# Graph network and mixture of experts on one core: the beginning, the end and the handover between the two stages in another order

## The edit

Beginning: the first group's rows come in two loads of two graphs, one issued by SyncE and one by ScalarE; adjacency is loaded by ScalarE. The first group's layernorm, its roots (power -0.5 on GpSimd), layer a with its high and low part, and layer b go in two halves with banks of their own. Filler matmuls between layers go from 4 to 2 and from 3 to 1. Layer a of group 1 stands within step 0, behind layer d's first two chunks. The low part of A is made later, and so are the parts of the gate weights.

Handover (the last step of the graph stage): on TensorE the gate's logits and layer e's last chunk stand ahead of the first expert transposes, and the turning of layer e ahead of the first hidden layer. ScalarE and VectorE follow: the u_t copy ahead of xe's high part, the first half of the routing ahead of xe's low part, the second behind it.

End: the last two blocks are finished and stored tile by tile instead of in pairs. GpSimd's drains stand behind blocks 6, 11 and 16 instead of 7 and 14.

```diff
+        HALF = W // 2
+        first_a = [(slice(0, HALF), ps_a, a_half_done, ax_half_h_set, ax_half_l_set),
+                   (slice(HALF, W), ps_d[0], a_done, ax_h_set, ax_l_set)]
+        def parts(n):
+            if n < NB - 2:
+                return [slice(2 * h, 2 * h + 2) for h in halves(n)]
+            return [slice(t, t + 1) for t in range(TILES[n])]
+        def parts_before(n):
+            return sum(len(parts(m)) for m in range(n))
+        def load_x_half(eng, half):
+            j = 2 * half
+            src = x_rows[j * P:(j + 2) * P, :].rearrange("(b n) d -> n b d", b=2)
+            eng.dma_start(xin[0][:, j:j + 2, :], src).then_inc(x_half_in[half], 16)
...
 # SyncE
-            load_x(0)
-            sp.dma_start(adj_sb[:, :], adj).then_inc(adj_in, 16)
+            load_x_half(sp, 0)
             sp.dma_start(gw1[:, :], gnn_w1).then_inc(gw1_in, 16)
             load_x(1)
...
 # GpSimd
+            def power1_half():
+                pool.wait_ge(ve1_half_set, 1)
+                nc.gpsimd.tensor_tensor(rstd1[:, 0:2], ve1[:, 0:2], minus_half[:, 0:2], ALU.pow).then_inc(rstd1_half_set, 1)
+                pool.wait_ge(ve1_set, 1)
+                nc.gpsimd.tensor_tensor(rstd1[:, 2:4], ve1[:, 2:4], minus_half[:, 2:4], ALU.pow).then_inc(rstd1_set, 1)
-            power1(0)
+            power1_half()
...
-                for h in halves(n):
-                    pool.wait_ge(res_set, halves_before(n) + h + 1)
-                    for t in range(2 * h, 2 * h + 2):
+                for h, part in enumerate(parts(n)):
+                    pool.wait_ge(res_set, parts_before(n) + h + 1)
+                    for t in range(part.start, part.stop):
...
-                if n in (7, 14):
+                if n in (6, 11, 16):
                     nc.gpsimd.drain()
 # ScalarE
-            act.wait_ge(gw1_in, 16)
-            high(gw1_h[:, :], gw1[:, :], w_high)
+            load_x_half(act, 1)
+            act.dma_start(adj_sb[:, :], adj).then_inc(adj_in, 16)
             act.wait_ge(at_done, 1)
             high(at_f[:, :], ps_f[:, 0:P], at_split)
             high(at_h[:, :], ps_f[:, 0:P], at_split)
+            act.wait_ge(gw1_in, 16)
+            high(gw1_h[:, :], gw1[:, :], w_high)
...
-            layer_a(0)
+            for cols, bank, done, high_set, _ in first_a:
+                act.wait_ge(done, 1)
+                high(ax_h[:, cols], bank[:, cols], high_set)
             act.wait_ge(gw2_in, 16)
-            for j in range(J1):
-                high(gw2_h[:, j, :], gw2[:, j, :], w_high)
+            high(gw2_h[:, 0, :], gw2[:, 0, :], w_high)
             layer_b(0)
+            high(gw2_h[:, 1, :], gw2[:, 1, :], w_high)
             layer_c(0)
-            layer_a(1)
-            act.wait_ge(gw3_in, 16)
-            high(gw3_h[:, :, :], gw3[:, :, :], w_high)
...
-                if not first and not last:
+                if not last:
                     layer_a(i + 1)
+                if first:
+                    act.wait_ge(gw3_in, 16)
+                    high(gw3_h[:, :, :], gw3[:, :, :], w_high)
...
-                if last:
-                    xe_high(0)
...
-                if i - 1 >= THIRDS:
+                if i - 1 >= THIRDS and not last:
                     gate_exp(i - 1)
                 layer_e(i)
                 if not last:
                     layer_c(i + 1, range(J1 - 1))
                 if last:
+                    xe_high(0)
+                    gate_exp(i - 1)
+                layer_e_turned(i)
+                if last:
                     act.wait_ge(b1_set, 1)
                     hidden(0, 0)
-                layer_e_turned(i)
 # VectorE: statistics of group 0 in two halves, adj * adj between them; then
+            ln1_apply(0)
             dve.wait_ge(gw1_in, 16)
             dve.wait_ge(w_high, 1)
             low(gw1_l[:, :], gw1[:, :], gw1_h[:, :], w_low)
-            ln1_apply(0)
-            dve.wait_ge(at_split, 2)
-            low(at_l[:, :], at_f[:, :], at_h[:, :], at_split)
-            ln1_sums(1)
...
-            layer_a(0)
+            for cols, bank, _, high_set, low_set in first_a:
+                dve.wait_ge(high_set, 1)
+                low(ax_l[:, cols], bank[:, cols], ax_h[:, cols], low_set)
+            ln1_sums(1)
+            dve.wait_ge(xn_set, GB)
             ln1_stats(1)
...
+            layer_c(0)
             ln1_apply(1)
-            layer_c(0)
-            layer_a(1)
...
+                if not last:
+                    layer_a(i + 1)
                 if first:
                     rest_of_start()
-                if not first and not last:
-                    layer_a(i + 1)
...
                 if last:
                     norm(0)
+                    route_begin(g)
                     xe_low(0)
+                    route_end(g)
+                    route_prob(g)
...
 # TensorE
-            layer_a(0)
-            keep_clock(ps_e, 4)
+            layer_a_first()
+            keep_clock(ps_e, 2)
             pe.wait_ge(w_high, 1)
             pe.wait_ge(w_low, 1)
-            layer_b(0)
-            keep_clock(ps_e, 3)
+            layer_b(0, range(GB // 2))
+            layer_b(0, range(GB // 2, GB))
+            keep_clock(ps_e, 1)
             layer_c(0)
-            layer_a(1)
-            pe.wait_ge(small_in, 48)
-            nc.tensor.transpose(ps_s[:, 0:E * FC], b1_in[:, :], ident[0:E * FC, 0:E * FC]).then_inc(b1_done, 1)
-
-            pe.wait_ge(w_low, 1 + J1)
-            pe.wait_ge(w_high, 1 + J1)
-            pe.wait_ge(at_split, 3)
...
-                if not first and not last:
+                if first:
+                    pe.wait_ge(small_in, 48)
+                    nc.tensor.transpose(ps_s[:, 0:E * FC], b1_in[:, :], ident[0:E * FC, 0:E * FC]).then_inc(b1_done, 1)
+                if not last:
                     layer_a(i + 1)
...
                     layer_e(i, range(1))
                     gate_t(i - 1, last)
                     layer_e(i, range(1, 3))
-                    pe.wait_ge(xn2_t_set, i - THIRDS)
-                    transposes(0)
                     gate_logits(i - 1)
                     layer_e(i, range(3, J2))
+                    transposes(0)
+                    layer_e_turned(i)
                     hidden(0, 0)
-                    layer_e_turned(i)
                     gate_counts(i - 1)
```

More of the change, by code:

```diff
@@ L207, in adj_gnn_moe_kernel @@
         a_done, ax_h_set, ax_l_set = sem("a_done"), sem("ax_h_set"), sem("ax_l_set")
+        x_half_in = [sem(f"x_half_in{i}") for i in range(2)]
+        half_link, ve1_half_set, rstd1_half_set = sem("half_link"), sem("ve1_half_set"), sem("rstd1_half_set")
+        a_half_done, ax_half_h_set, ax_half_l_set = sem("a_half_done"), sem("ax_half_h_set"), sem("ax_half_l_set")
         b_done, h1_set = sem("b_done"), sem("h1_set")
@@ L264, in spans, with x_loads @@
                 at += nt
+        def load_x_half(eng, half):
+            j = 2 * half
+            src = x_rows[j * P:(j + 2) * P, :].rearrange("(b n) d -> n b d", b=2)
+            eng.dma_start(xin[0][:, j:j + 2, :], src).then_inc(x_half_in[half], 16)
+        def x_loads(g):
+            return 16 * (uses(g) - (g % 2 == 0))
         @block.sync
@@ L575, in times_prob @@
                                           scale=taken[n % RING][:, t, ROW_PROB:ROW_PROB + 1])
-                if t % 2:
+                if any(part.stop == t + 1 for part in parts(n)):
                     op.then_inc(y_set, 1)
@@ L679, in ln1_sum @@
                 if j == 0:
-                    dve.wait_ge(x_in[g % 2], 16 * uses(g))
+                    dve.wait_ge(x_in[g % 2], x_loads(g))
                 op = v.bn_stats(stat1[:, j, :], xin[g % 2][:, j, :])
@@ L689, in ln1_stats @@
             def ln1_stats(g):
-                dve.wait_ge(ln1_link, 2 * g + 1)
+                dve.wait_ge(ln1_link, 2 * g - 1)
                 for j in range(GB):
@@ L694, in ln1_stats @@
                 op.then_inc(ln1_link, 1)
-                dve.wait_ge(ln1_link, 2 * g + 2)
+                dve.wait_ge(ln1_link, 2 * g)
                 v.tensor_scalar(ve1[:, :], mv1[:, :, 1], LN_EPS, None, ALU.add).then_inc(ve1_set, 1)
@@ L701, in ln1_apply @@
                     dve.wait_ge(a_done, g)
-                dve.wait_ge(rstd1_set, g + 1)
+                    dve.wait_ge(rstd1_set, g + 1)
                 for j in range(GB):
+                    if g == 0 and j == 0:
+                        dve.wait_ge(rstd1_half_set, 1)
+                    if g == 0 and j == 2:
+                        dve.wait_ge(rstd1_set, 1)
                     v.tensor_scalar(xn[:, j, :], xin[g % 2][:, j, :], mv1[:, j, 0:1], rstd1[:, j:j + 1],
@@ L713, in ln1_shift @@
                                        ).then_inc(shift1_set, 1)
[L715 to L719, removed]
+            for half in range(2):
+                at = slice(2 * half, 2 * half + 2)
+                for j in range(2 * half, 2 * half + 2):
+                    if j % 2 == 0:
```

(57 more changed lines are left out.)

## The program it belongs to

```
x: (64, 128, 128) f32, adj: (128, 128) f32        # 64 graphs of 128 nodes, 128 features
A = adj * adj
h = relu(A @ (layernorm(x) @ W1))                 # W1: 128 x 256
h = relu(A @ (h @ W2))                            # W2: 256 x 512
x = x + A @ (h @ W3)                              # W3: 512 x 128
t = layernorm(x)                                  # 8192 tokens of 128
idx, prb = top-1 of softmax(t @ gate_w + gate_b)  # 8 experts
pos = rank of the token among those of its expert; kept = pos < 1280
hid = relu(t @ w1[idx] + b1[idx])                 # 128 -> 512
y = (hid @ w2[idx] + b2[idx]) * prb * kept        # 512 -> 128
out = x + nan_to_num(y)
```

## Baseline

| what | value |
|---|---|
| time, median of 3 runs | 404.87 us (403.1 to 404.96) |
| the profiled execution: time, span of the core | 402.11 us, 400.4 us |
| mean granted clock of TensorE over the span | 0.987 of full speed |
| busy: TensorE matmuls, VectorE, ScalarE, GpSimd | 96%, 77%, 65%, 45% |
| TensorE busy in 0 to 5, 5 to 10, 10 to 15 us | 3.43, 3.67, 5.00 us |
| TensorE busy in 240 to 245, 245 to 250, 250 to 255 us | 3.90, 4.41, 5.00 us |
| granted clock in the same three stretches | 1.00, 0.70, 0.96 |
| last TensorE work; last store issued; end of the span | about 390.6, 396.9, 400.4 us |

### One profiled run, no edit

One profiled execution on the slowest core, in us unless ns is written; L12 is line 12 of the kernel. 1 busy time (PEld: TensorE's weight loads), 2 busy tenths in 40 slices (PEclk: granted clock), 3 DMA queues, 4 the chain that ended last, 5 costly groups with the idle time before them and its releaser, 6 DMA issues. The chain is left out here.

```text
span 400.4 us, 7762 instructions
## 1 busy us (share of the span) xinstructions
PE 385.1 (96%) x2661; PEld 339.5 (85%) x2661; DVE 310.1 (77%) x1158; ACT 260.5 (65%) x553; POOL 181.5 (45%) x191
## 2 busy tenths in 40 slices
PE   7999999999999999999999998999999999999990
PEld 6888888888888888888888877999799999989890
DVE  5677977987897898897887776779786777676772
ACT  3566476567567567567557433566888888788760
POOL 2221244334334425435434450357777366655665
PEclk9999999999999999999999998999999999999996
DMA  7961524424423423330320206105312132311001
GB/s 225 348 228 54 154 85 133 133 65 123 138 74 108 139 84 96 88 98 22 88 63 12 61 21 162 31 12 140 107 47 67 32 83 60 103 47 34 4 16 40
DMA packets 50200, 36.27 MB, mean 91 GB/s; under 512 B 4644, under 2 KB 44554, under 8 KB 50160
## 3 DMA queue, kind: packets, MB, share of 16 engines
q1 hardware_dynamic: 39216, 25.98, 22.1%
q0 software_dynamic: 4608, 6.64, 5.2%
q10 hardware_dynamic: 6336, 3.15, 2.6%
HBM read 19.52 MB, written 19.17 MB: 97 GB/s over the span
## 5 line engine op out<-in xcount | busy, mean ns | idle before, releaser
L456 POOL DMA_INDIRECT out<-y,res_row x80 | 81.4, 1017 | 43.8 <-issue 27.3
L413 POOL DMA_INDIRECT slots<-row,slot_no x64 | 64.6, 1010 | 38.6 <-DVE slot_no L888 17.6
L505 ACT ACTIVATE h_h<-bank 128x512 fp32r<-128x512 f32 x64 | 38.3, 598 | 60.0 <-PE bank L1143 60.0
L1338 PE MATMUL bank<-w_sb,hid 128*128 128x128 f32 x640 | 76.1, 276 | 0.1
L1338 PEld LDWEIGHTS bank<-w_sb,hid 128*128 128x128 f32 x640 | 73.6, 192 | 0.7 <-ACT hid L585 0.5
L585 ACT ACTIVATE hid<-bank,b_t 128x512 f32<-128x512 f32 (+1 forms) x100 | 55.9, 602 | 19.2 <-PE bank L1143 18.9
L1139 PE MATMUL bank<-ah_h,gw_h 128*128 128x512 f32 x128 | 53.6, 418 | 0.3 <-DVE h_l L735 0.2
L420 POOL TENSOR_TENSOR row<-ve,minus_half 128x4 f32<-128x4 f32 x16 | 16.3, 1021 | 77.8 <-DVE ve L775 77.7
L1140 PE MATMUL bank<-ah_h,gw_l 128*128 128x512 f32 x128 | 50.6, 395 | 0.0
L1143 PE MATMUL bank<-ah_l,gw_h 128*128 128x512 f32 x128 | 50.5, 395 | 0.0
L735 DVE SCALAR_TENSOR_TENSOR h_l<-bank,h_h 128x512 fp32r<-128x512 f32 x64 | 43.5, 681 | 2.2 <-ACT h_h L505 2.2
(11 more groups left out here) (150 smaller groups left out, 899.4 us busy)
## 6 DMA issues: line engine op xcount, KB each, us to landing
slots<-no_row SPq DMA_DIRECT2D x4, 1320.0 KB, 8.5
row<-in_x SPq DMA_DIRECT2D x16, 256.0 KB, 3.0
out<-row SPq DMA_DIRECT2D x16, 256.0 KB, 2.4
taken<-slots SPq DMA_DIRECT2D x15, 264.0 KB, 2.9
xin<-in_x ACTq DMA_DIRECT2D x12, 256.0 KB, 2.6
w_in<-in_L_ffn_w SPq DMA_DIRECT2D x8, 256.0 KB, 3.7
w_sb<-in_L_ffn_w SPq DMA_DIRECT2D x8, 256.0 KB, 3.9
taken<-slots SPq DMA_DIRECT2D x10, 132.0 KB, 2.7
```

The costliest lines, as they stand in the source:

```text
L413: nc.gpsimd.indirect_dma_start(out=slots, out_offset=bass.IndirectOffsetOnAxis(slot_no[g % ROWS][:, j:j + 1], 0), in_=row[g % ROWS][:, j, ...
L456: nc.gpsimd.indirect_dma_start(out=out_rows, out_offset=bass.IndirectOffsetOnAxis(res_row[n % YR][:, t:t + 1], 0), in_=y[n % YR][:, t, :], ...
L505: nc.scalar.activation(h2_h[:, k, :], ps_d[k % 2][:, :], ACT.Relu).then_inc(h2_h_set, 1)
L1338: op = mm(dst, hid[:, k, t * P:(t + 1) * P], w2_sb[:, e, k, :], start=k == 0 and t == 2 * half and col == 0, stop=k == FC - 1 and t == 2 * ...
```

## Expected

TensorE, busy 96% of the span, was taken as the bound, so only its gaps could be won: 2.3 + 2.3 + 0.3 = 4.9 us, less 0.2 for friction, 404.87 - 4.7 = 400.2 us, range 398.0 to 403.0.

## Timing with the edit

New time over old: 0.9883, so faster.

The changed kernel takes 399.0 us (median of 4 runs, 398.58 to 400.67), the kernel before 404.03 us beside it (403.1 to 404.96). The ratio is 0.9883 with a 95% interval of 0.9841 to 0.9925: faster, by 3.0 to 6.4 us. Its profiled execution took 400.67 us with a span of 398.9 us.

A forecast was written before the change was run, and what follows sets the result against it.

The forecast's parts named there:

- Beginning: Start of the kernel, up to the first gw2 matmul: halved first group and moved layer a matmuls counted as 2.3 us won.
- Handover: Wait for xe before the experts: idle time and lower clock cost about 3.7 us, of which 2.3 us is won.
- End: Last stores: single-tile stores win at most the 0.4 us GpSimd waited; counted 0.3 us, the moved drains nothing.
- new waits: At the handover: waits for xe_h and xe_l (0.6 and 0.7 us of work) take about 1.4 us back.
- a wait that TensorE had there anyway: Beginning: the next group's eight L1167 matmuls (1.06 us), moved behind the first gw2 products, fill an existing TensorE wait.
- The slower rival: Clock falls at beginning and handover with fewer fillers, and a late drain holds the stores: 406 us; chance of slower 0.08.

## Looking back

### Why the prediction was right, and where it was not

The forecast was 400.2 us (398.0 to 403.0) as the sum of 2.3 us at the beginning, 2.3 us at the handover and 0.3 us at the end. The time, 399.0 us, lies in the range, and the direction was right. The sum came out, its terms did not all, and that their errors offset each other was luck.

- **Handover, counted 2.3 us: right, and the main cause.** In the kernel before, TensorE waits 1.70 us there for xe, which is made from the first slot rows, and its clock then falls to half. With the new handover alone the kernel took 400.24 us beside 402.63 us, 2.4 us less. In the profiled executions before and after the change, the stretch from the last gate transposes to the first expert output fell from 12.01 to 9.68 us. The mechanism was as forecast: with the gate logits and the last chunk of layer e ahead of the transposes, TensorE no longer waits for the slot rows, its clock no longer falls, and new waits take a part back. The forecast's sizes inside this term were off and offset each other. Two executions of the old order in which the clock stayed up took 9.83 us with a wait of 0.99 us and 10.88 us with one of 2.02 us, that is about 8.85 us without it. So wait and clock cost 12.01 - 8.85 = 3.2 us (counted: 3.7 us; the forecast took the stretch at the lower clock to be about 4.5 us, the granted clock shows about 3.4 us), and the new waits cost 0.8 us (counted: 1.4 us).
- **What the forecast did not see there is that this price is paid by chance.** It took the one profiled execution for all of them. The kernel before takes 401.05, 402.62 or 404.31 us (medians of 16, 16 and 8 runs), with mean clocks of about 0.991, 0.988 and 0.985, and none of the eight runs of the changed kernel lies under 0.992. With filler matmuls in the wait of the kernel before, all ten runs kept 0.990 or more, so it is that wait in which the clock falls. Where the clock stays up anyway, the new handover is worth about 0.8 us (400.24 against 401.05 us); where it falls, 2.4 to 4.1 us.
- **Nor did it see that the new beginning does the same.** With the new beginning alone, and the old order at the handover, the kernel took 399.04 us beside 402.63 us. In its trace the slot rows came sooner, TensorE waited 0.99 us instead of 1.70 us, and the clock stayed up in all six runs. Its first expert output comes at 251.55 us, with the new handover alone at 251.62 us, with both at 251.69 us. So each of the two changes removes the fall of the clock, and it can be won only once. Why the load comes sooner is open, and so is why that kernel is only 0.3 us behind the changed one (398.78 us in the same series).
- **Beginning, counted 2.3 us: right to the first gw2 product (group 0's first matmul with W2), then given back.** In two of the three traces with the new beginning that product starts 2.07 and 2.26 us earlier (12.68 and 12.49 against 14.75 us), though the W1 product before it comes only 0.80 and 1.09 us earlier (8.84 and 8.55 against 9.64 us; 1.5 us was estimated). What failed is "a wait that TensorE had there anyway", into which layer a of group 1 was moved: layer a is 1.06 us of work, the wait before the third gw2 chunk was about 0.2 us, and at the W1 product of group 1 0.72 us were left. The gate parts (six small operations on VectorE that prepare the gate's weights), which the forecast did not price, then hold up u_l, the low part that layer f waits for; TensorE waits 0.57 us for it, and at group 2 the lead is gone (30.81 against 30.77 us). With the old beginning put back into the changed kernel it took 399.53 us beside 398.8 us: 0.7 us, and by the traces' spans 0.2 us; the two were run in different series.
- **The moved adjacency load was not priced either.** Issued by SyncE it landed after 2.4 to 2.7 us in five traces, issued by ScalarE after 3.2, 3.7 and 4.4 us in three. VectorE stood idle for it in two of those three, for 0.71 and 1.47 us, ahead of the statistics of the second half.
- **End, counted 0.3 us: too small.** The new end alone brought 1.0 us between runs of like clock (400.04 against 401.05 us). The traces show two parts: about 0.5 us between the last output matmul and the last store, where the stores now follow each other without a hitch, as forecast (at most 0.4 us was counted), and 0.66 us between the last store and the end of the span (3.83 instead of 4.49 us), which the forecast did not have; it counted the moved drains as nothing. That it is the drains, and not the single tiles, is not shown.
- **The slower rival** (the clock falling at the beginning for want of filler, and a drain that holds the last stores) did not come true, but something near it did: in both profiled executions of the changed kernel eight filler matmuls behind the adjacency's square took 1.92 us, where they took 1.06 us before and with the new beginning alone. In the first of the two the adjacency also landed late, and the first gw2 product came only 0.53 us earlier than before.

The errors stood against each other: 1.6 us or more too much at the beginning, 0.7 us too little at the end, and a kernel before that was slower in the runs the result was measured with (404.03 us) than in two later series (402.63 and 401.38 us).

### What to carry to other kernels

Where an engine waits for a load whose landing time varies, put work that is ready ahead of the wait. In two traces with the new handover the slot rows could be used 2.51 and 1.48 us after the last gate transposes, and the stretch to the first expert output took 9.79 and 9.67 us: a load about 1 us later cost 0.1 us. The scatter between runs shrinks as well as the median. When such a wait is followed by a lower granted clock, sort the runs by their mean clock before a gain is put down to one part of a change. Work that is moved behind the critical chain is won only as far as there is a wait to receive it, and small operations that are "not urgent" must not stand ahead of a tile that another engine needs next.

### What the runs showed of the hardware

- The granted clock of TensorE fell to 0.50 (1.2 GHz of 2.4 GHz) in 247 to 249 us of the kernel before, after TensorE had been busy for 0.90 of the 2.00 us from 243 us on and for 1.41 of the next 2.00 us, with 1.70 us of idle time in one piece; but in an execution with 2.02 us of idle time at the same place (the kernel before with the new end alone) it stayed at 1.00. The length of the wait alone does not decide it. The Trainium skill, "TensorE: Matmul & The Clock Gate", section "Part 1: The HAM clock gate", says that the throttled state is the default and activity releases it; the fall after the idle stretch agrees with that.
- At the beginning the view gives a granted clock of 1.00 for 5 to 10 us of the changed kernel, while eight filler matmuls there took 1.92 us that take 1.06 us in the kernel before. The durations decide, and they say about half speed. The Trainium skill, same page, section "Seeing it yourself", warns that the clock's trace events are not to be trusted one by one. What fails here is something else: the trace's record of the clock begins only with the first rise, 10.3 us into this execution, and the view shows 1.00 before it.
- The first slot rows could be used 2.83 to 4.49 us after their load was issued, in eight traces with the same bytes and the same queue: 2.83 to 3.43 us in the three with the new beginning, 4.15 to 4.49 us in the five with the old one. The adjacency's 64 KB landed after 2.4 to 2.7 us from SyncE's queue (five traces) and after 3.2 to 4.4 us from ScalarE's (three).
